# Layer 0 of a compressed interaction network: six tiles of pairs in fp32 and 32 pairs as stacked head and tail in fp32r

**Trace summary.** The page is one execution under the profiler, slowest core; times in us unless marked ns, Lnnn a source line. Parts: engine busy times, 40 slices in busy tenths (PEclk is TensorE's granted clock), DMA queues, the critical chain, the costliest instruction groups (busy, mean ns, idle before and its releaser), DMA issues.

```text
span 700.6 us, 10417 instructions
## 1 busy us (share of the span) xinstructions
PE 678.6 (97%) x2773; PEld 497.2 (71%) x2773; DVE 577.8 (82%) x1976; ACT 349.3 (50%) x1055; POOL 422.4 (60%) x396
## 2 busy tenths in 40 slices
PE   4799999999999999999999999999999999999998
PEld 4646676777777777777778777767676777768583
DVE  6669998989999999889892698989999999999400
ACT  2436363755555554656460363646465545546302
POOL 6457987637888787548885388445454554545400
PEclk8999999999999999999999999999999999999999
DMA  7724330003330310023320120003330302000000
GB/s 161 283 59 108 101 89 3 2 1 99 108 104 19 85 27 4 0 57 104 101 67 3 46 64 5 1 14 101 99 101 5 96 12 80 1 0 1 0 1 0
DMA packets 29920, 38.74 MB, mean 55 GB/s; under 512 B 10157, under 2 KB 15426, under 8 KB 29605
## 3 DMA queue, kind: packets, MB, share of 16 engines
q1 hardware_dynamic: 23926, 36.14, 16.9%
q0 software_dynamic: 4352, 1.12, 2.0%
q10 hardware_dynamic: 1582, 0.82, 0.7%
HBM read 10.09 MB, written 0.00 MB: 14 GB/s over the span
## 4 chain that ended last, share of the span: by engine, by line
PE 82%; DVE 11%; DMA 3%; issue 1%; SPq 1%; ACT 0%; ACTq 0%
PE y_ps L437 19%; PE y_ps L439 18%; PE y_ps L438 18%; PE acc L419 14%; DVE prod L725 7%; PE z_ps L453 5%; PE g_ps L446 4%; DMA g_sum<-in_L_rec_W 2%; PE y_ps L559 2%; DVE x_tail L699 1%; DVE z L703 1%; SPq L295 1%; DVE w_tail L665 1%; DMA rep<-in_tbl 1%; PE y_ps L500 1%
## 5 line engine op out<-in xcount | busy, mean ns | idle before, releaser
L725 DVE SCALAR_TENSOR_TENSOR prod<-y_ps,x_p,prod 128x128 f32<-128x128 f32 x1600 | 435.9, 342 | 47.3 <-PE y_ps L439 45.0
L861 ACT ACTIVATE prod<-y_ps,x_p 128x128 f32<-128x128 f32 x768 | 219.1, 368 | 274.3 <-PE y_ps L439 272.5
L437 PE MATMUL y_ps<-w_head,x_head 128*128 128x512 f32 (+1 forms) x640 | 307.0, 480 | 4.2 <-DVE prod L725 4.1
L439 PE MATMUL y_ps<-w_head,x_tail 128*128 128x512 f32 (+1 forms) x640 | 249.5, 390 | 0.0
L438 PE MATMUL y_ps<-w_tail,x_head 128*128 128x512 f32 (+1 forms) x640 | 249.3, 389 | 0.0
L351 POOL TENSOR_TENSOR prod<-prod 128x896 f32<-128x896 f32 x64 | 135.6, 2119 | 172.2 <-DVE prod L725 171.5
L341 POOL DMA_INDIRECT emb<-in_tbl,idx x136 | 139.9, 1028 | 50.8 <-issue 29.8
L437 PEld LDWEIGHTS y_ps<-w_head,x_head 128*128 128x128 f32 x640 | 120.4, 188 | 60.4 <-DVE prod L725 20.7
L438 PEld LDWEIGHTS y_ps<-w_tail,x_head 128*128 128x128 f32 x640 | 120.7, 189 | 45.6 <-issue 23.6
L439 PEld LDWEIGHTS y_ps<-w_head,x_tail 128*128 128x128 f32 x640 | 120.2, 188 | 26.1
L419 PE MATMUL acc<-z_ring,w_tiles 117*128 117x512 f32 (+1 forms) x224 | 114.3, 594 | 0.7 <-DVE z_ring L687 0.7
(11 more groups left out here) (93 smaller groups left out, 284.9 us busy)
## 6 DMA issues: line engine op xcount, KB each, us to landing
rep<-x_sb SPq DMA_DIRECT2D x350, 78.0 KB
g_sum<-in_L_rec_W SPq DMA_DIRECT2D x2, 2496.0 KB, 13.0
emb<-in_tbl,idx POOLq DMA_INDIRECT x136, 2.6
rep<-in_W_top SPq DMA_DIRECT2D x1, 768.0 KB, 4.7
z_ring<-in_L_rec_W SPq DMA_DIRECT2D x1, 760.5 KB, 5.4
rep<-in_W_top SPq DMA_DIRECT2D x1, 512.0 KB, 5.4
rep<-in_tbl ACTq DMA_DIRECT2D x7, 70.0 KB
rep<-in_tbl SPq DMA_DIRECT2D x6, 70.0 KB
```

The lines of the kernel that those rows point to most:

```text
L437: pe.matmul(dst, head, wh, start=True, stop=False)
L439: pe.matmul(dst, tail, wh, start=False, stop=True).then_inc(y_ready, 1)
L725: nc.vector.scalar_tensor_tensor(lane, src, x0_scalar(t, j), lane, ALU.mult, ALU.add).then_inc(dve_done, 1)
L861: nc.scalar.activation(prod[:, t % 2, i], y_ps[(t * BANKS + k) % SLOTS][:, m * H:(m + 1) * H], ACT.Copy, scale=x0_scalar(t, j)).then_inc(a ...
```

**Timings so far.**

| what | value |
|---|---|
| time, median of 3 runs | 704.09 us (703.2 to 704.21) |
| the profiled execution: its own time, its span | 702.4 us, 700.6 us |
| TensorE matmul busy | 678.6 us, 97% of the span |
| VectorE busy | 577.8 us, 82% |
| GpSimd busy | 422.4 us, 60% |
| ScalarE busy | 349.3 us, 50% |
| chain that ended last | TensorE 82%, VectorE 11%, DMA 3% |
| layer-0 matmuls in the chain | 14% of the span |

**Reference program.**

```python
# x0 = stacked rows of the 39 tables, (512, 39, 16); W0 (128, 39*39), W1, W2 (128, 39*128)
def _cin_layer(X0, Xi, W, b):
    H = W.shape[0]
    F0_, Fi = (X0.shape[1], Xi.shape[1])
    Wr = W.reshape(H, F0_, Fi)
    return jnp.einsum('hjk,bjd,bkd->bhd', Wr, X0, Xi) + b[None, :, None]
...
for W, b in Ws:                       # three layers, H = 128 each
    Xi = _cin_layer(X0, Xi, W, b)
    res.append(Xi.sum(axis=2))
z = jnp.concatenate(res, axis=1)
...
h = jnp.concatenate([z, dense_ctx], axis=1)
h = jnp.maximum(h @ W_top1 + b_top1, 0.0)
h = jnp.maximum(h @ W_top2 + b_top2, 0.0)
y = h @ W_top3
```

**Change tried.** Layer 0 has 780 pairs. Six tiles now hold 117 to 128 rows of them, and 32 pairs of the last distance are a tile `S` of their own. For `S`, VectorE makes the products, ScalarE rounds them twice into 32 rows each of an fp32r tile of 96 rows, VectorE writes the rests into the last 32 rows, and TensorE does one fp32r product against weights stacked as head, tail, head. The placement of the layer-0 work between the banks, the loads of the factors, the preparation of the weights and the first step's order change with it. The tile of products goes to `z_ring` with five buffers and one more for `S`. Cut:

```diff
--- before.py
+++ after.py
...
 ND = (NF + 1) // 2
 DPT = P // NF
-NT0 = -(-ND // DPT)
+NT0 = 6
+ROW_F = P - DPT * NF
+FIRST = [(0, 0, NF), (NF, 0, NF), (2 * NF, 0, NF), (DPT * NF, 0, ROW_F)]
+STACK = 32
+S = NT0
+
+SECOND = [[(NF * i, DPT * t + i, NF) for i in range(DPT)] for t in range(NT0)] + [[(0, 19, STACK)]]
+SECOND[3] = [(0, 9, 32), (32, 51, 7), (39, 10, 32), (71, 50, 7), (78, 11, 29), (107, 11, 10)]
+for tile, field in enumerate((18, 21, 28, 29, 30)):
+    SECOND[tile].append((DPT * NF, field, ROW_F))
+
+
+WEIGHTS = [[(NF * i, DPT * t + i, 0, NF) for i in range(DPT)] for t in range(NT0)] + [[(0, 19, 0, STACK)]]
+WEIGHTS[0] += [(117, 18, 0, 11)]
+WEIGHTS[1] += [(117, 18, 21, 11)]
+WEIGHTS[2] += [(118, 11, 29, 10)]
+WEIGHTS[3] = [(0, 9, 0, 32), (32, 19, 32, 7), (39, 10, 0, 32), (71, 18, 32, 7), (78, 11, 0, 29), (107, 18, 11, 10),
+              (120, 10, 32, 7)]
+WEIGHTS[4] += [(119, 9, 32, 7)]
+assert sorted((dd, j + i) for tile in WEIGHTS for _, dd, j, n in tile for i in range(n)) == [
+    (dd, j) for dd in range(ND) for j in range(NF)]
...
+L0_ORDER = (S,) + tuple(range(NT0))
 DVE_L0 = (15, 16, 17, 18, 25, 26, 27)
-PE_L0 = (18, 19, 21, 22, 28, 29, 30)
+ACT_STACK, DVE_STACK = 18, 19
+PE_L0 = (19, 21, 22, 28, 29, 30, 31)
...
 def l0_rows(t):
-    return NF * min(DPT, ND - DPT * t)
+    return max(row + n for row, _, n in SECOND[t])
+
+
+def products_until(s, t):
+
+
+    order = (0, 1, 2, S, 3, 4, 5) if s == 0 else L0_ORDER
+    return (NT0 + 1) * s + order.index(t) + 1
...
+        w0_stack = sb("w0_stack", [3 * STACK, H], F32R)
...
-        rep = sb("rep", [P, 2, 1 + NT0, N])
-        z_ring = sb("z_ring", [P, Z_RING, N])
+        rep = sb("rep", [P, 2, 2 + NT0, N])
+        z_ring = sb("z_ring", [P, Z_RING + 1, N])
+        z_last = z_ring[0:STACK, Z_RING]
+        z_stack = sb("z_stack", [3 * STACK, N], F32R)
         z_flat = z_ring[:].rearrange("p r n -> p (r n)")
         w0_raw = z_flat[:, 0:NF * NF]
-        w0_sym = z_flat[:, 2048:2048 + ND * NF].rearrange("p (d j) -> p d j", d=ND)
+        w0_rows = z_flat[:, 2048:2048 + (NT0 + 1) * P].rearrange("p (t r) -> p t r", r=P)
...
-        w0_turns = [(a, min(a + 4, NT0 - 1)) for a in range(0, NT0 - 1, 4)] + [(NT0 - 1, NT0)]
+        w0_turns = [(0, 4), (4, NT0), (S, S + 1)]
...
-        NF_LOADS = [DPT] + [min(DPT, ND - DPT * t) for t in range(NT0)]
+        w0_pieces = []
+        for t, runs in enumerate(WEIGHTS):
+            for row, d, j, n in runs:
+                cut = min(max(NF - d - j, 0), n)
+                w0_pieces += [(t, row + a, d, j + a, b_ - a) for a, b_ in ((0, cut), (cut, n)) if b_ > a]
+        W0_PIECES = len(w0_pieces)
+
+
+        REP_RUNS = [FIRST] + SECOND
+        NF_LOADS = [len(runs) for runs in REP_RUNS]
...
-                first = DPT * max(t - 1, 0)
-                for i in range(min(DPT, ND - first)):
-                    row = first + i if t > 0 else 0
-                    sp.dma_start(rep[i * NF:(i + 1) * NF, s % 2, t],
-                                 x0_sb[row:row + NF, s % SPC]).then_inc(ld_rep[s % 2][t], 16)
+                for row, field, n in REP_RUNS[t]:
+                    sp.dma_start(rep[row:row + n, s % 2, t],
+                                 x0_sb[field:field + n, s % SPC]).then_inc(ld_rep[s % 2][t], 16)
...
             def l0_product(s, t):
-                n = NT0 * s + t
-                pe.wait_ge(z_ready, n + 1)
+                if t == S:
+                    pe.wait_ge(z_tailed, s + 1)
+                    pe.matmul(acc0[:], w0_stack[:], z_stack[:], start=False, stop=True).then_inc(l0_summed, 1)
+                    return
+                pe.wait_ge(z_ready, products_until(s, t))
                 if t == 0:
                     wait(pe, z0_made, s)
                 r = l0_rows(t)
-                mm = pe.matmul(acc0[:], w0_tiles[0:r, t], z_ring[0:r, n % Z_RING], start=t == 0, stop=t == NT0 - 1)
-                mm.then_inc(l0_summed if t == NT0 - 1 else z_used, 1)
+                pe.matmul(acc0[:], w0_tiles[0:r, t], z_ring[0:r, (NT0 * s + t) % Z_RING], start=t == 0,
+                          stop=False).then_inc(z_used, 1)
...
-            pe.wait_ge(w0_staged, 2 * ND - 1)
+            pe.wait_ge(w0_staged, W0_PIECES + 1)
             for g in range(HOT_TURNS, HOT_TURNS + W0_TURNS):
                 turn_weights(g)
+
+            pe.wait_ge(w0_tailed, 1)
...
-            nc.vector.tensor_copy(pick[:, 0:DPT], diagonals(0, 0, DPT)).then_inc(pick_made, 1)
-            nc.vector.tensor_copy(pick[:, DPT:], diagonals(0, 1, SPREAD * DPT)).then_inc(pick_made, 1)
+            for b_, runs in enumerate(REP_RUNS[0:1 + SPREAD]):
+                for row, field, n in runs:
+                    nc.vector.tensor_copy(pick[:, b_, row:row + n], ident[0:ROWS_X0, field:field + n]).then_inc(pick_made, 1)
...
-            nc.vector.tensor_copy(w0_sym[:, 0, :], diagonal(0, NF)).then_inc(w0_staged, 1)
-            for d in range(1, ND):
-                nc.vector.tensor_tensor(w0_sym[:, d, 0:NF - d], diagonal(d, NF - d), diagonal(NF * d, NF - d),
-                                        ALU.add).then_inc(w0_staged, 1)
-                nc.vector.tensor_tensor(w0_sym[:, d, NF - d:NF], diagonal(NF * (NF - d), d), diagonal(NF - d, d),
-                                        ALU.add).then_inc(w0_staged, 1)
+            nc.vector.memset(w0_rows[:, 2:NT0, DPT * NF:], 0.0).then_inc(w0_staged, 1)
+            dve.wait_ge(w0_staged, 1)
+            for t, row, d, j, n in w0_pieces:
+                dst = w0_rows[:, t, row:row + n]
+                if d == 0:
+                    nc.vector.tensor_copy(dst, diagonal(0, NF)).then_inc(w0_staged, 1)
+                    continue
+
+                k = (j + d) % NF
+                nc.vector.tensor_tensor(dst, diagonal(NF * j + k, n), diagonal(NF * k + j, n), ALU.add).then_inc(w0_staged, 1)
+
+            dve.wait_ge(w_copied, HOT_TURNS + W0_TURNS)
+            nc.vector.tensor_tensor(w0_stack[STACK:2 * STACK], turn_bank(HOT_TURNS + W0_TURNS - 1)[0:STACK, 0:P],
+                                    w0_stack[0:STACK].bitcast(F32), ALU.subtract).then_inc(w0_tailed, 1)
...
             def l0_products(s, t):
                 n = NT0 * s + t
-                if t == 0:
+                first, last = products_until(s, t) == (NT0 + 1) * s + 1, t == S
+                if first:
                     wait(dve, ld_rep[s % 2][0], 16 * NF_LOADS[0] * rep_loads(s, 0))
                 wait(dve, ld_rep[s % 2][1 + t], 16 * NF_LOADS[1 + t] * rep_loads(s, 1 + t))
                 factors = rep[:, s % 2, 1 + t]
+                if s == 0 and first:
+                    dve.wait_ge(first_made, 1)
                 if s == 0 and t < SPREAD:
-                    dve.wait_ge(first_made, 1)
                     dve.wait_ge(rows_spread, t + 2)
                     factors = y_ps[1 + t % (SLOTS - 1)]
-
-                if n >= Z_RING:
-                    old_s, old_t = divmod(n - Z_RING, NT0)
-                    if old_t == NT0 - 1:
-                        dve.wait_ge(l0_summed, old_s + 1)
-                    else:
-                        dve.wait_ge(z_used, (NT0 - 1) * old_s + old_t + 1)
+                if not last and n >= Z_RING:
+                    dve.wait_ge(z_used, n - Z_RING + 1)
                 r = l0_rows(t)
-                nc.vector.tensor_tensor(z_ring[0:r, n % Z_RING], rep[0:r, s % 2, 0], factors[0:r, :],
+                nc.vector.tensor_tensor(z_last if last else z_ring[0:r, n % Z_RING], rep[0:r, s % 2, 0], factors[0:r, :],
                                         ALU.mult).then_inc(z_ready, 1)
+
+            def z_tails(s):
+                dve.wait_ge(z_headed, 2 * s + 2)
+                nc.vector.tensor_tensor(z_stack[2 * STACK:], z_last, z_stack[0:STACK].bitcast(F32),
+                                        ALU.subtract).then_inc(z_tailed, 1)
...
-            for t in range(NT0):
+            for t in (0, 1, 2, S, 3, 4):
                 l0_products(0, t)
+            z_tails(0)
+            l0_products(0, 5)
...
-                            l0_products(s + 1, l0_at.index(at))
+                            l0_products(s + 1, L0_ORDER[l0_at.index(at)])
+                        if at == DVE_STACK:
+                            z_tails(s + 1)
...
+                if (kind, a) == ("w0", S):
+
+                    nc.scalar.activation(w0_stack[0:STACK], turn_bank(g)[0:STACK, 0:P], ACT.Copy)
+                    nc.scalar.activation(w0_stack[2 * STACK:], turn_bank(g)[0:STACK, 0:P], ACT.Copy).then_inc(w_copied, 1)
+                    return
...
+            def z_heads(s):
+                act.wait_ge(z_ready, products_until(s, S))
+                wait(act, l0_summed, s)
+                for i in range(2):
+                    nc.scalar.activation(z_stack[i * STACK:(i + 1) * STACK], z_last, ACT.Copy).then_inc(z_headed, 1)
...
+            z_heads(0)
...
+                    if s + 1 < STEPS and g * BANKS + k == ACT_STACK:
+                        z_heads(s + 1)
```

(30 more changed lines are left out.)

**After the run.** The edit cost 2.4% of the run time.

| what | before | after |
|---|---|---|
| time, median | 704.15 us (703.2 to 710.83, 4 runs) | 721.63 us (718.91 to 722.98, 4 runs) |
| the profiled execution: its own time, its span | 702.4 us, 700.6 us | 720.37 us, 718.6 us |
| ratio, after to before | | 1.0243, 95% interval 1.0213 to 1.0274 |

A forecast was written before the change was run, and what follows sets the result against it. The prediction took TensorE to set the time in the steady steps, busy for all 43.00 us of a 43 us stretch. Its sum was 704.1 - 9.3 - 0.6 + 1.5 + 0.3 = 696.0 us, 8 times in 10 within 693.5 to 701.5.

The forecast's parts named there:

- The 0.62 us that TensorE saves in each step: Steady steps: one fp32r pass (0.24 us) replaces one fp32 layer-0 product (0.86 us); over fifteen steps 9.3 us saved.
- Most of VectorE's new pass will be absorbed, 1.5 us of new stall: VectorE's added pass for the rests, behind three crowded products: mostly absorbed, 0.1 us of stall allowed per step, 1.5 in all.
- the crowded group: VectorE's crowded layer-0 products set the pace: about 1 us paid per step, about 710 us; slower by over 0.2%: chance 0.07.
- The preparation, 3 to 4 us later of which 0.3 us would be left: Before the steps: extra weight pieces and copies delay TensorE 3 to 4 us; its 3.01 us load wait leaves about 0.3.
- the first step, 0.6 us gained: First step's group: about 0.6 us gained, since the product of the stacked rows fits into a wait of VectorE.

**Why the prediction was wrong.**

The prediction was 696.0 us, within 693.5 to 701.5; the changed kernel took 721.63 us, and 704.15 us before.

**The main cause: a load needed first was issued last.** The step that failed: the prediction added up TensorE's products, VectorE's passes and the preparation, and had no term for the loads of the factors, though the change makes 31 loads per step out of 23 and has VectorE begin with the tile that is loaded last. SyncE issues a load every 0.78 us, so in the first step affected the last of 31 is issued 22.9 us after the first and lands 2.0 us after its issue. In the four steps whose loads cannot start a whole step ahead it came 3.6 to 5.4 us too late: VectorE waited 16.7 us there in all, TensorE 17.4 us, and after the first hole, in which it had stood idle for 6 us, TensorE ran at a granted clock of about 0.5, 1.2 GHz, from 74 to 78 us, a product at 2.07 instead of 0.86 us. With nothing changed but the place of that one load (the early load, below) the kernel took 699.39 us, 22.2 us less; in the traces 22.1 us lie in those four steps, 14.4 us as idle time of TensorE and 7.7 us as the price of the lower clock. The kernel before with its first tile loaded last kept its time, 704.73 us: it has 23 loads, and the eight more are the other half of the cause. The load itself took 2.04 us from issue to landing, for 32 rows of 2 KB. The Trainium skill, "DMA: Bandwidth & Descriptors", "Anatomy of one DMA — SWDGE (gpsimd) path", puts the fixed cost of a DMA on GpSimd's path at about 2 us, most of it the confirmation at the target; this load goes by SyncE's queue, and its time is as long. With the early load no wait on it was left, so this latency alone was hidden; the queue of issues ahead of it was not.

**The 0.62 us that TensorE saves in each step, with one fp32r pass in place of a seventh fp32 product: right as a price, about half of it kept.** The passes measured 0.24 and 0.86 us after the change too. With the same 32 pairs as a plain fp32 product of 32 rows the kernel with the early load took 715.45 us against 699.39, 1.0 us a step. But with the early load steps 2 to 15 (the distances from one step's sum over the layer-0 products to the next) are shorter than before by 4.8 us in all, 0.34 us each, and not evenly: steps 3, 7, 9 and 11 keep 0.62 to 0.66 us, the other ten between 0.44 us and a loss of 0.09 us. In six of these ten (2, 4, 5, 6, 8 and 10) TensorE waits for VectorE ahead of its first layer-0 product, which it did not before; the timeline of TensorE in step 5 with the early load:

```profile
...
218.01 0.33 PE L478 MATMUL y_ps<-w_head,x_tail 128*128 128x384 f32 x1
218.78 1.12 PE L458 MATMUL acc<-z_ring,w_tiles 128*128 128x512 f32 x2 [0.45 <-DVE z_ring L735]
...
```

TensorE's idle time in steps 2 to 15 grew by 1.4 us, from 4.7 to 6.1 us, which is near the allowance of 1.5 us; but 3.9 us are missing against 14 x 0.62 = 8.7 us, and the other 2.5 us stand in records of TensorE that last longer. What lengthens them was not isolated.

**"Most of VectorE's new pass will be absorbed, 1.5 us of new stall": the pass was absorbed, and the stall did not come from it.** Without the pass for the rests and ScalarE's roundings the changed kernel took 721.73 us, no less than with them, and the short waits of TensorE in steps 5, 6 and 10 stayed. The prediction had argued that TensorE's first fp32 product comes one bank later; but VectorE's product for it comes one bank later too (behind bank 16, not 15), since the stacked pairs are made first, so the distance between the two did not grow. Yet VectorE did join the path in the steady steps: between 160 and 360 us its scaled products have 7.2% of the chain before and 16.7% with the early load. With the early load, moving TensorE's first product one bank later gave 698.1 us, and moving VectorE's first four products one bank earlier 703.98 us, with 11.6 us of waits for banks. Which of VectorE's instructions holds TensorE up there was not isolated. The prediction named the crowded group as the way to the slower side, at about 710 us by the price of the new pass and the roundings; that mechanism was not seen, and it did not set the outcome. (The 0.68 us that the prediction gave as the distance from one such pass to the next is how long one lasts; it is in no term of its sum.)

**The preparation, 3 to 4 us later of which 0.3 us would be left, and the first step, 0.6 us gained: too small to be told.** TensorE's first product of the small tables moved from 15.29 to 18.00 us, 2.7 us, and its product with the next weights from 24.72 to 24.70 us: the wait of 3.01 us for their load took it all, as the prediction had it. The first bank of layer 1 started at 52.93 us instead of 53.68. But each of these is one execution: with the same preparation and early load it started at 54.19 us, and in the kernel before with another order of loads at 55.32 us, so that differences under 1.6 us show nothing here.

With the load in its place the kernel took 699.39 us, 3.4 us above the forecast, and inside its range. Steps 2 to 15 kept 0.28 us too little each, 3.9 us, and step 1 was 1.5 us longer instead of 0.62 us shorter, 2.1 us: a slow pass of VectorE (2.60 us) stood ahead of TensorE's first product, which waited 2.42 us. Of these 6.0 us the prediction had allowed 1.5, which leaves 4.5 us; the 1.1 us from there to 3.4 lie within what the start and the end of single executions differ by.

**What to carry to other kernels.**

When a change gives a consumer a new order, put the order in which its data is loaded beside it, and count the loads: a prefetch goes through a queue with a price per load, here about 0.78 us for loads of 7 to 39 rows. Look at the steps where the prefetch starts late (the first one, and each where a new block of the source is made) and not at the typical one; four such steps of 16 turned a gain of 0.6% into a loss of 2.4%. And a saving on the busiest engine can be worth less than its price when another is nearly as busy: about half of it was left here, where VectorE had been 93% busy before (185.97 of the 200 us from 160 to 360). That VectorE's load is the reason is likely, and not shown.

**What the runs showed of the hardware.**

- In the kernel with the stacked pairs in plain fp32, an fp32 product with 32 rows of weights is slower than one with 128: 1.05 us against 0.86 us for 512 columns, and the fp32r pass behind it takes 0.43 instead of 0.23 us. The product of 78 rows, in the kernel before, costs 0.86 us like the full one. An fp32r pass with 96 rows costs the usual 0.24 us.
- VectorE's product of two operands in SBUF, 0.68 us as a rule, took 1.72 us in the kernel before and 2.60 us with the early load in single cases, in stretches where GpSimd was busy too (5.61 and 5.67 of 6 us from 68 to 74 us). What each waits for was not tried.
- In each of the changed kernel's four holes, where TensorE waited for 3.7 to 6.0 us, its granted clock fell from 1.00 to 0.50, and it was 1.00 again behind them. Beside 14.4 us of idle time this cost 7.7 us.
- Loads issued by SyncE take 0.55 to 1.44 us of its queue, 0.74 us in the median, though they move only 7 to 39 rows of 2 KB.
